# A chunked delta-rule decoder layer: the 32 level in 32x32 tiles, no products with a zero state, and the output projection inside the delta stage

**Profiler page.** How to read it: one execution, slowest core, us unless ns; L and a number is a source line. 1 busy time by engine, 2 the same in 40 slices (tenths; PEclk the granted TensorE clock), 3 DMA queues, 4 the chain that set the end, 5 groups by cost and what they waited for, 6 DMA issues and landing times. The chain is left out here.

```text
span 1249.8 us, 18897 instructions
## 1 busy us (share of the span) xinstructions
PE 1071.2 (86%) x6423; PEld 860.1 (69%) x6424; DVE 635.7 (51%) x1479; ACT 474.3 (38%) x1031; POOL 412.1 (33%) x270
## 2 busy tenths in 40 slices
PE   5999979861989999999789999778978633999996
PEld 5455545442989999999779999667757431767764
DVE  4334894961477498322323333227778540555554
ACT  4676656531544555555322222224414100122221
POOL 1476556552245445445101100134220113122222
PEclk9999989875989999999989999979989756999999
DMA  5367648457975876775111111094000083011110
GB/s 178 120 242 262 211 155 315 175 213 238 300 239 187 268 214 201 252 218 177 62 58 51 50 50 34 13 365 132 1 0 1 0 264 125 23 33 31 31 31 1
DMA packets 116633, 172.40 MB, mean 138 GB/s; under 512 B 61521, under 2 KB 83924, under 8 KB 114390
## 3 DMA queue, kind: packets, MB, share of 16 engines
q1 hardware_dynamic: 114694, 167.30, 40.4%
q0 software_dynamic: 1872, 4.22, 1.0%
HBM read 107.54 MB, written 64.86 MB: 138 GB/s over the span
## 5 line engine op out<-in xcount | busy, mean ns | idle before, releaser
L511 PE MATMUL pj_p<-pj_w_qkv,pj_n_t 128*128 128x512 f32 x384 | 177.5, 613 | 9.3 <-ACT pj_act L470 9.3
L511 PEld LDWEIGHTS pj_p<-pj_w_qkv,pj_n_t 128*128 128x128 f32 x384 | 72.8, 197 | 91.9 <-issue 78.8
L1963 PE MATMUL ex_h_ps<-expert_w,ex_x_t 128*128 x184 | 84.5, 603 | 1.5 <-issue 1.0
L1982 PE MATMUL ex_y_ps<-ex_w,ex_h_t 128*128 x368 | 83.3, 379 | 2.2 <-DVE ex_h_t L2138 2.2
L1020 POOL TENSOR_TENSOR dl_decay<-dl_gb,mask_far 128x1024 f32<-128x1024 f32 x16 | 37.9, 2370 | 141.1 <-DVE dl_attn_t L967 102.4
L470 ACT ACTIVATE pj_act<-pj_p 128x512 f32<-128x512 f32 x96 | 54.2, 595 | 61.4 <-PE pj_p L511 61.3
L1982 PEld LDWEIGHTS ex_y_ps<-ex_w,ex_h_t 128*128 128x128 f32 x368 | 68.2, 190 | 11.2 <-issue 2.9
L1270 POOL TENSOR_TENSOR ff_rstd<-ff_var,ff_half 128x1 f32<-128x1 f32 x32 | 17.3, 541 | 169.7 <-DVE ff_var L1215 169.7
L414 POOL TENSOR_TENSOR pj_rn<-pj_rn,pj_half 128x16 f32<-128x16 f32 x16 | 46.5, 2905 | 81.0 <-DVE pj_rn L386 80.6
L1135 PE MATMUL ff_at<-ffn_Wo,ff_o_t 128*128 128x256 f32 x256 | 60.7, 392 | 9.5 <-DMA ff_o_t<-o_dram 8.8
L2138 DVE TENSOR_SCALAR ex_h_t<-ex_ht,ex_b_now 128x128 f32<-128x128 f32 x184 | 49.7, 343 | 33.1 <-PE ex_ht L1974 30.1
(11 more groups left out here) (277 smaller groups left out, 2357.8 us busy)
## 6 DMA issues: line engine op xcount, KB each, us to landing
qkv_dram<-pj_act SPq DMA_DIRECT2D x16, 1536.0 KB, 5.8
pj_decay<-grow_dram SPq DMA_DIRECT2D x16, 512.0 KB, 4.5
kt_dram<-pj_k_t SPq DMA_DIRECT2D x16, 512.0 KB, 6.5
at_dram<-pj_a_t SPq DMA_DIRECT2D x16, 512.0 KB, 2.9
dl_gb<-grow_dram SPq DMA_DIRECT2D x16, 512.0 KB, 4.5
dl_k_t<-kt_dram SPq DMA_DIRECT2D x16, 512.0 KB, 5.5
dl_q_in<-qkv_dram SPq DMA_DIRECT2D x16, 512.0 KB, 6.3
dl_a_t<-at_dram SPq DMA_DIRECT2D x16, 512.0 KB, 6.9
```

Source lines behind the costliest of these rows:

```text
L511: last = nc.tensor.matmul(proj[(6 * n + c) % 4][:], n_t[:, n, k, :], w_qkv[:, k, j * 512:(j + 1) * 512], start=(k == 0), stop=(k == KD - 1))
L1963: last = nc.tensor.matmul(ps_h[i][:], x_t[:, k, :], w1[:, ds(e, 1), k, i * 512:(i + 1) * 512].rearrange("p o f -> p (o f)"), start=(k == 0 ...
L1982: last = nc.tensor.matmul(ps_y[:], h_t[:, f, :], w2[:, ds(e, 1), f, :].rearrange("p o d -> p (o d)"), start=(f == 0), stop=(f == FT - 1))
```

**Old kernel.**

| What | us |
|---|---|
| Median of 3 runs (lowest, highest) | 1248.35 (1246.66, 1249.27) |
| Profiled execution, its own time | 1251.58 |
| Its span | 1249.8 |
| TensorE matmuls busy, over the span | 1071.2 (86%) |
| VectorE, ScalarE, GpSimd busy | 635.7, 474.3, 412.1 |
| `attn`, L1135, x256 instructions | 60.7 |
| First feed-forward product, L1153, x512 | 59.9 |
| Second feed-forward product, L1163, x256 | 58.0 |
| `x32`, `t10`, `t32`: L738, L748, L755, x256 each | 33.6, 11.0, 32.0 |
| `k_state`, `q_state`, `new_state`: L781, L802, L811, x256 each | 32.8, 32.8, 31.3 |
| TensorE in the projection stage waits for ScalarE's L470, VectorE's L374, GpSimd's L416 | 9.3, 8.2, 6.6 |
| TensorE in the delta stage waits for VectorE's L952 before `solve_rhs` | 6.1 |

**Computes.**

```python
def _L0_attn_ref(x, Wq, Wk, Wv, Wb, Wa, Wo, ln1_w, ln1_b, ln2_w, ln2_b, W1, b1, W2, b2):
    H, K, V = 8, 128, 128                      # b, t = 4, 512; D = 256; F = 1024
    n = layernorm(x, ln1_w, ln1_b)
    q = l2norm(silu(n @ Wq).reshape(b, t, H, K))
    k = l2norm(silu(n @ Wk).reshape(b, t, H, K))
    v = silu(n @ Wv).reshape(b, t, H, V)
    beta, alpha = sigmoid(n @ Wb), sigmoid(n @ Wa)
    # for each t: S = a_t (I - b_t k k^T) S + b_t v k^T ;  o_t = S^T q_t ;  S starts at zero
    o = gdn_recurrence(q, k, v, alpha, beta).reshape(b, t, H * V) @ Wo
    x = x + o
    h = layernorm(x, ln2_w, ln2_b)
    return x + (gelu(h @ W1 + b1) @ W2 + b2)

x = _layernorm(x + _L0_attn_ref(x, ...))       # then cross-attention, then experts
```

**Change tried.** Four things are changed. The 32 level uses 32x32 quarters of the array: only the blocks needed are stored, loaded and multiplied, and the separate product `t10` and its copy are gone. Chunks that open a batch skip the products with the state, chunks that close one do not make a new state, and `keep` is gone. The output projection with its residual addition runs in the delta stage, a chunk behind, and its result stays on the chip in `x1_all`. The solve's steps in the projection stage are dealt out as twelve pieces over four turns, not three pieces over three turns. With these, loads of the delta stage have semaphores of their own and another order.

```diff
 # project_stage
-        a_t = [sb(f"a_t{u}", [P, H, P]) for u in range(2)]
+        a_top = [sb(f"a_top{u}", [P, 2, H, BS]) for u in range(2)]
+        a_low = [sb(f"a_low{u}", [P, H, P // 2]) for u in range(2)]
...
-                if n in (5, 9):
-                    load_blocks((n - 5) // 4)
-                if n in (11, 16):
-                    store_solved((n - 11) // 5)
+                if n in (5, 11):
+                    load_blocks(n // 6)
+                if n in (11, 17):
+                    store_solved(n // 6 - 1)
...
-                lo, hi = (0, 10, 20, BS - 1)[part:part + 2]
+                lo, hi = (0, 2, 5, 7, 9, 12, 15, 17, 20, 23, 25, 28, BS - 1)[3 * turn + part:3 * turn + part + 2]
...
-                        nc.vector.tensor_tensor(a_t[m % 2][:, g * GH:(g + 1) * GH, :], kk[g][:],
-                                                decay[m % DECAYS][:, g * GH:(g + 1) * GH, :], ALU.mult).then_inc(at_ready, 1)
+                        nc.vector.tensor_tensor(a_top[m % 2][:, :, mine, :].rearrange("p b h i -> p h b i"),
+                                                kk[g][:, :, TOP].rearrange("p h (b i) -> p h b i", i=BS),
+                                                decay[m % DECAYS][:, mine, TOP].rearrange("p h (b i) -> p h b i", i=BS),
+                                                ALU.mult).then_inc(at_ready, 1)
+                        nc.vector.tensor_tensor(a_low[m % 2][:, mine, :], kk[g][:, :, LOW], decay[m % DECAYS][:, mine, LOW],
+                                                ALU.mult).then_inc(at_ready, 1)
 # delta_stage, loads
+                sp.dma_start(q_in[u][:], qkv_dram[rows, 0:HW].rearrange("p (h d) -> p h d", h=H)).then_inc(q_loaded[u], 16)
+                sp.dma_start(gb[u][:], grow_dram[n * H:(n + 1) * H, :].partition_broadcast(P)).then_inc(gb_loaded[u], 16)
+                sp.dma_start(k_t[u][:], kt_dram[rows, :].rearrange("p (h t) -> p h t", h=H)).then_inc(kt_loaded[u], 16)
...
-                sp.dma_start(a_t[u][:], at_dram[rows, :].rearrange("p (h t) -> p h t", h=H)).then_inc(done, 16)
-                sp.dma_start(dsel[u][Q0, :, 0, :], solved(1, n, 0)).then_inc(done, 16)
-                sp.dma_start(dsel[u][Q2, :, 1, :], solved(1, n, 2)).then_inc(done, 16)
+                sp.dma_start(a64[u][TOP, :, :],
+                             at64_dram[n * 64:(n + 1) * 64, :].rearrange("p (h i) -> p h i", h=H)).then_inc(at_loaded[u], 16)
+                for i, mine in enumerate((a01[u][Q0, :, :], a23[u][Q2, :, :])):
+                    sp.dma_start(mine,
+                                 at32_dram[(2 * n + i) * BS:(2 * n + i + 1) * BS, :].rearrange("p (h i) -> p h i", h=H)
+                                 ).then_inc(at_loaded[u], 16)
...
-            sp.wait_ge(zeros, ZEROS)
 # delta_stage, TensorE
                 for h in range(H):
-                    last = nc.tensor.matmul(l32[:, h, :, :], a_t[n % 2][:, h, :], dsel[n % 2][:, h, :, :],
+                    nc.tensor.matmul(l32[Q1, h, :], a01[n % 2][Q0, h, :], ltop[n % 2][Q0, h, Q0],
+                                     start=True, stop=True, skip_group_check=True)
+                    last = nc.tensor.matmul(l32[Q3, h, :], a23[n % 2][Q2, h, :], ltop[n % 2][Q2, h, Q0],
                                             start=True, stop=True, skip_group_check=True)
...
+            def t32(n):
+                pe.wait_ge(y32_ready, n + 1)
+                pe.wait_ge(tri_loaded[n % 2], 16 * NB * (n // 2 + 1))
+                diag = tinv_t[n % 2]
+                for h in range(H):
+                    nc.tensor.matmul(l32[Q1, h, :], diag[Q1, h, Q1], y32[Q1, h, :],
+                                     start=True, stop=True, skip_group_check=True)
+                    nc.tensor.matmul(l32[Q2, h, :], y32[Q3, h, :], diag[Q3, h, Q3],
+                                     start=True, stop=True, skip_group_check=True)
+                    last = nc.tensor.matmul(l32[Q0, h, :], y32[Q1, h, :], diag[Q1, h, Q1],
+                                            start=True, stop=True, skip_group_check=True)
+                last.then_inc(t32_done, 1)
...
+            def project(n):
+                if n == 0:
+                    pe.wait_ge(wo_loaded, 16)
+                pe.wait_ge(o_copied, 2 * n + 2)
+                for h in range(H):
+                    last = nc.tensor.matmul(at, o_sb[:, h, :], wo[:, h, :], start=(h == 0), stop=(h == H - 1),
+                                            skip_group_check=True)
+                last.then_inc(at_done, 1)
...
             for n in range(NT):
                 more = n + 1 < NT
-                k_state(n)
+                if not first(n):
+                    k_state(n)
                 t64(n)
-                q_state(n)
                 if more:
                     q_transposes(n + 1)
+                if n:
+                    project(n - 1)
                 solve_rhs(n)
                 if more:
                     x32(n + 1)
                     kq_products(n + 1)
-                new_state(n)
+                if not first(n):
+                    q_state(n)
+                if not final(n):
+                    new_state(n)
+                if more:
+                    t32(n + 1)
                 outputs(n)
                 if more:
-                    t10(n + 1)
-                    t32(n + 1)
                     x64(n + 1)
+            project(NT - 1)
 # delta_stage, VectorE
+            def residual(n):
+
+                if n == 0:
+                    dve.wait_ge(b2_loaded, 16)
+                dve.wait_ge(at_done, n + 1)
+                nc.vector.tensor_tensor(x1_all[:, n, :], at, x_all[:, n, :], ALU.add).then_inc(x1_ready, 1)
+                dve.wait_ge(x1_ready, n + 1)
+                nc.vector.tensor_tensor(x_all[:, n, :], x_all[:, n, :], b2[:], ALU.add).then_inc(xb_ready, 1)
+                dve.wait_ge(xb_ready, n + 1)
+                nc.vector.tensor_tensor(x_all[:, n, :], x_all[:, n, :], x1_all[:, n, :], ALU.add).then_inc(base_ready, 1)
...
-                right_side(n)
-                if more:
+                if not first(n):
+                    right_side(n)
+                if more and not first(n + 1):
                     q_decayed(n + 1)
+                if n:
+                    residual(n - 1)
                 solve_part(n, 0)
 # ffn_stage, TensorE and VectorE
                 ffn1(n)
-                if has(n, 2):
-                    attn(n + 2, u)
                 if has(n, 1):
                     z_transposes(n + 1)
                 ffn2(n)
...
+            def before_ffn(n):
+                moments(0, n, tile_of(x1_all, n))
                 if not (isinstance(n, int) and n == 0):
                     dve.wait_ge(zt_done, n)
+                nc.vector.tensor_scalar(z[:], tile_of(x1_all, n), rstd[0][:], shift[0][:], ALU.mult, ALU.add).then_inc(z_ready, 1)
...
             def step(n, u):
+                if has(n, 1):
+                    before_ffn(n + 1)
                 after_ffn(n, u)
-                if has(n, 2):
-                    after_attn(n + 2, u)
```

More of the change, by code:

```diff
@@ L129, in project_stage @@
     x_all = x_rows[:, :, 0:D]
-    qkv_dram, grow_dram, kt_dram, at_dram, blocks_dram, solved_dram = (
-        scratch[c] for c in ("qkv", "grow", "kt", "at", "blocks", "solved"))
+    qkv_dram, grow_dram, kt_dram, at32_dram, at64_dram, blocks_dram, solved_dram = (
+        scratch[c] for c in ("qkv", "grow", "kt", "at32", "at64", "blocks", "solved"))
     ORDER = (2, 3, 0, 1, 4, 5)
@@ L565, in _, with delta_stage, first, final @@
                     key_products(m)
-def delta_stage(nc, a, ident, scalars, mask_far, ffn_weights, scratch, o_dram):
-    qkv_dram, grow_dram, kt_dram, at_dram, blocks_dram, solved_dram = (
-        scratch[c] for c in ("qkv", "grow", "kt", "at", "blocks", "solved"))
+def delta_stage(nc, a, ident, x_rows, x1_all, scalars, mask_far, ffn_weights, scratch):
+    qkv_dram, grow_dram, kt_dram, at32_dram, at64_dram, blocks_dram, solved_dram = (
+        scratch[c] for c in ("qkv", "grow", "kt", "at32", "at64", "blocks", "solved"))
+    x_all = x_rows[:, :, 0:D]
+    wo, b2 = ffn_weights["Wo"], ffn_weights["b2"]
+    def first(n):
+        return n % CB == 0
+    def final(n):
+        return n % CB == CB - 1
+    def later(n):
+        return n - (n + CB - 1) // CB
+    def passing(n):
+        return n - n // CB
+    def inner(n):
+        return later(n) - n // CB
+    def key_loads(n):
+        return sum(not final(m) for m in range(n % 2, n + 1, 2))
     with ExitStack() as ctx:
@@ L638, in load_early @@
                     sp.wait_ge(x64_done, n - 1)
-                    sp.wait_ge(kg_ready, n - 1)
                     sp.wait_ge(far_ready, n - 1)
+                    if later(n - 1):
+                        sp.wait_ge(kg_ready, later(n - 1))
+                rows = slice(n * P, (n + 1) * P)
+                sp.dma_start(q_in[u][:], qkv_dram[rows, 0:HW].rearrange("p (h d) -> p h d", h=H)).then_inc(q_loaded[u], 16)
```

(86 more changed lines are left out.)

319 lines of the change are left out of this document (140 added, 179 removed).

**Estimate beforehand.** TensorE was taken to bound the delta and feed-forward stages, with z a new limit in the latter. Terms 13 - 5 - 21 - 4 - 5 - 8 = -30 us, plus a few for overlap, gave 1215 us, 1199 to 1231 likely.

**After the run.** Run time went down by 4.5%.

The kernel after the change takes 1191.93 us (median of 4 runs, 1190.13 to 1195.62) beside 1248.76 us for the kernel before in the same comparison: a ratio of 0.9552, 95% interval 0.9525 to 0.9579, 56.8 us less. The profiled executions have spans of 1188.3 and 1249.8 us, so the two traces differ by 61.5 us: the one after is the fastest of its four runs, the one before is slower than its median.

What follows compares the result with a forecast made beforehand.

Steps and rivals of the forecast that it cites:

- TensorE bounds the delta stage: Delta stage: a chunk of 128 rows takes about 18.6 us of TensorE with almost no wait.
- The 32 level takes 3.1 us a chunk in place of 4.3: Delta stage: 32 + 48 small instructions replace 1.8 + 0.6 + 1.9 us of TensorE, -1.2 us a chunk.
- a few more: Small tiles on different quarters of the array may overlap, gaining a few us beyond the summed -30.
- The output projection: 3.5 us a chunk in the delta stage: Delta stage: the projection comes in at 3.5 us of TensorE a chunk, +56 us.
- -4 for the missing load: Start of the feed-forward stage: no output has to come back from memory, -4 us.
- A feed-forward tile takes 9.0 us, since z (the normalized input of the first product) becomes the limit: Feed-forward stage: transposes wait for z behind VectorE, so a tile gains 1.7 us, not 3.5; -21 us over the stage.
- Some 5 of the 6.5 us of waits for the right side go: Delta stage: the projection fills the place where TensorE waited for the right side, -5 us.
- The smaller pieces save 8 us in the projection stage: Projection stage: smaller solve pieces spare some TensorE waits for ScalarE (9.3) and VectorE (8.2) and the halved clock, -8 us.
- The delta stage starts 5 us earlier, with the first loads in another order: Delta stage's start: TensorE waited 25.6 us for a load; queries now come alone and first, with fewer bytes, -5 us.
- State, later stages.: Delta stage: twelve state products of 2.0 us fall away, -24 us; state, gates and later stages are otherwise unchanged.

**Why the prediction had the direction and missed the size.**

The forecast was 1215 us, with 1199 to 1231 likely; the kernel takes 1191.93. Faster was right, the gain of 33 us was too small: it is 56.8.

**The main cause of the gain is the 32 level in 32x32 products.** With that level's products put back into their old shapes and all else as after (on stand-in data, so without the joined blocks in the result), the kernel took 1240.56 us: 48.6 us of the 56.8. Next come the products with the zero state: put back as twelve blocks they cost 20.5 us. The output projection's move gave nothing (the kernel with it put back took 1183.67 us, some 8 less), nor did the smaller solve pieces (1192.06 us with the old ones). These single differences sum to 61 us and not to 56.8; the kernel before differed by 3 us between the comparisons, and what one part is worth can depend on the others.

**"TensorE bounds the delta stage": right.** Both kernels with TensorE work put back became slower by about all of that work: 48.6 us for a level that takes 4.20 us a chunk and not 1.26, 47 us over 16 chunks, and 20.5 for twelve blocks of about 1.9 us.

**"The 32 level takes 3.1 us a chunk in place of 4.3": the step that failed most.** It takes 1.26, 16 x 1.84 = 29 us less than I summed; I priced the 80 small instructions one behind the other. The prediction named overlap between quarters, but only as "a few more". It has two parts. Overlap: with the products of each quarter issued together and not alternating, same instructions, the kernel took 1209.99 us, 18.1 more, and the level 2.46 us a chunk. Price: I took 39 ns an instruction from a block of sixteen (0.62 us to the next start); inside a block of one quarter the sixteen start 33 ns apart, and the remaining 0.1 us is paid once a block, ahead of the large products. (32 + 48) x 33 ns is 2.64 us; 2.46 is measured, since the last instructions of one quarter still run beside the first of the next. The Trainium skill, "TensorE: Matmul & The Clock Gate", Part 3: Packing small matmuls, says that products on different 32x32 tiles of the array run concurrently, about 4 ns apart; the trace agrees, with starts at 434.73, 434.74 and 434.74. By that rule each of the two blocks is priced by its sixteen instructions on one tile and not by all of them; with the 33 ns of the row, that is an estimate of 2 x 16 x 33 ns = 1.1 us a chunk, and 1.26 is measured with the changes of shape.

**The output projection: 3.5 us a chunk in the delta stage, right; what its move takes out of the feed-forward side, miscounted.** It takes 3.46 us from its start to the next. But I took it out of the feed-forward stage's loop alone. In the kernel before two more projections stood ahead of that loop, the first at half pace (6.18 us), after a wait of 8.8 for the outputs from memory. From the last `outputs` of the delta stage to the first feed-forward product 22.40 us became 12.19, a whole projection included: -10.2, where my sum has -4 for the missing load and +3.5 for the last projection.

**"A feed-forward tile takes 9.0 us, since z (the normalized input of the first product) becomes the limit": right.** A tile in the middle of the stage takes 9.07, with TensorE waiting 1.5 us a tile for z, and the stretch lost 23.8 us, forecast 21. This is also why the move did not pay: the feed-forward stage lost 3.5 us of TensorE work a tile and became only 1.7 us a tile shorter, while the delta stage took the 3.5 less the waits that it covered. Beside the kernel with the projection put back, the delta stage takes 39.5 us more, the way from it to the first feed-forward product 7.9 less and the feed-forward stage 25.4 less. The limit is one of order: `x1_all` is complete before this stage starts, but VectorE computes the z of a tile behind the normalization of an earlier tile's output. No run here computes it earlier. That the projection covers TensorE's wait for VectorE's right side (the input of `solve_rhs`) is true (0.8 us after, 7.7 with the projection put back), but too little.

**"Some 5 of the 6.5 us of waits for the right side go": right, and undercounted.** Behind the longest of them, 4.71 us, TensorE's blocks ran long in the kernel before (timeline of TensorE: start, duration, engine, line, count; then the window of these blocks: length, busy time of PE, PEld, DVE, ACT, POOL with counts, granted clock, DMA share, GB/s):

```profile
366.36 3.75 PE L791 MATMUL dl_u<-dl_v_in,dl_tinv_t 128*128 128x128 f32 x16 [4.71 <-DVE dl_v_in L952]
369.90 3.52 PE L738 MATMUL dl_l<-dl_dsel,dl_a_t 128*128 128x64 f32 x16
373.21 3.08 PE L730 MATMUL dl_q<-dl_q_t,dl_k_t 128*128 128x128 f32 x16
...
366.00:374.00 8.00, 7.64 (x36) 7.67 (x37) 4.44 (x10) 1.72 (x4) 0.00 (x0) 0.50 0.21 30
```

The three took 1.95, 1.90 and 2.00 us elsewhere. The granted clock was 1.00 until TensorE fell idle for the 4.71 us, and 0.50 in this window: 1.2 and not 2.4 GHz. From the first start to the next block it is 9.8 us and not 5.4, some 4.4 us more for one wait, gone after (granted clock 1.00 from 340 to 580 us). On the other hand the chunks that open a batch, which now have no product with the state, have small new waits for ScalarE's copies, 3.2 us in all.

**"The smaller pieces save 8 us in the projection stage": wrong.** With the old pieces the kernel took 1192.06 us, the same. The last block of key products starts at 280.12 us, before at 277.30. The first piece of each group now stands ahead of the copies of k in VectorE's order, and waits there for transfers (waits of VectorE in the kernel after, 100 to 290 us: total, times, longest):

```profile
DVE pj_upper L340 <- DMA solved_dram<-pj_lower: 13.7, 1, 13.7
...
DVE pj_outer L118 <- DMA pj_blocks<-blocks_dram: 10.1, 1, 10.1
```

Behind these TensorE waits 6.85 and 3.32 us for k. With the old pieces put back, TensorE waits less for k (11.2 us, 25.7 after) and more for GpSimd (8.0, none after) and ScalarE (6.6, 1.0 after): 25.8 us and 26.7. The waits changed their names and nearly kept their sum.

**"The delta stage starts 5 us earlier, with the first loads in another order": right as a distance.** From the last key products to the first `x32` 30.64 us became 25.64; the later end of the projection stage took 2.8 of it.

**State, later stages.** For the twelve products with the state -24 us was forecast; put back, they cost 20.5. The unchanged later stages differ by 4.2 us between the two traces, with nearly the same waits, but some blocks ran slower in one than in the other (one block 4.65 us before, 3.01 after); I put that down to no part of the change.

**What cancelled.** By stretches, forecast against what the two traces show: up to the first `x32` -13 and -2.2 us; from there to the last `outputs` +4 and -21.1; on to the first feed-forward product 0 and -10.2; that stage -21 and -23.8; the rest 0 and -4.2. The gain of the first stretch was forecast 11 us too large, that of the others 42 us too small in all, so the total missed by less than its parts.

**Open:** why the level gives 24 us alone and 48.6 in the finished kernel. Alone, in the kernel before, it opened waits (right side 13.4 us for 6.1, a transfer of 5.6) and left the clock low behind them. With the projection put back the finished kernel has 7.7 us of the first and none of the second. The smaller loads and their own semaphores may be the reason; no run changed those alone.

**What to carry to other kernels.**

Price a block of small products by the longest row of them on one tile of the array, not by their number, and issue them so that neighbours use different tiles: here the order alone was worth 18 us. When work is moved between two stages, ask what fills the gap it leaves: a stage whose TensorE work shrinks can become a chain through the other engines and give only half back. Saved TensorE time shows up in full only if nothing waits behind it: put alone into the kernel before, this level gave 24 us and not 48.6, and new waits opened. And a wait that goes away is no gain by itself: the background work cut into smaller pieces removed the waits for two engines and lengthened those for a third by as much.

**What was not expected of the hardware.**

In the kernel after, three products of 32x32 started within 0.01 us and kept the pace of one, 33 ns a triple (the first of the sixteen triples starts at 434.73, the last at 435.23), although two of the three read the same rows of the array (`t32` reads partitions 32 to 63 in both). The Trainium skill, "TensorE: Matmul & The Clock Gate", Part 3: Packing small matmuls, says that weight loads overlap running products only where the row groups differ; here two products with one row group and different columns show no such cost: the pairs of `x32`, on two row groups, keep the same 33 ns, and so does one tile alone. The measurement decides.

In the projection stage two of the solve's instructions on VectorE, which take 0.42 us elsewhere, lasted as long as a large instruction of GpSimd that was under way (start, duration, engine, line; kernel after):

```profile
238.86 3.01 POOL L416 TENSOR_TENSOR pj_rn<-pj_rn,pj_half 128x16 f32<-128x16 f32 x1 [6.46 <-DVE pj_rn L383]
...
239.58 0.42 DVE L118 TENSOR_TENSOR pj_outer<-pj_blocks,pj_upper 128x252 f32<-128x252 f32 x1
...
241.94 3.61 POOL L418 TENSOR_TENSOR pj_act<-pj_act,pj_rn 128x2048 f32<-128x2048 f32 x1
242.62 3.21 DVE L118 TENSOR_TENSOR pj_outer<-pj_blocks,pj_upper 128x256 f32<-128x256 f32 x1
245.51 2.52 POOL L423 TENSOR_TENSOR pj_decay<-pj_decay,mask_far 128x1024 f32<-128x1024 f32 x1
245.87 2.45 DVE L121 TENSOR_TENSOR pj_upper<-pj_upper,pj_outer 128x256 f32<-128x256 f32 x1
248.35 0.42 DVE L118 TENSOR_TENSOR pj_outer<-pj_blocks,pj_upper 128x255 f32<-128x255 f32 x1
```

The solve's instructions at 242.62 and 245.87 take 3.21 and 2.45 us, each ending 0.3 us after GpSimd's, then 0.42 again. That is 4.8 us in one turn, and TensorE waits 3.37 us for k behind it. The Trainium skill, "SBUF — State Buffer", SBUF: two separate sides, says of the port pair that VectorE and GpSimd share that the first to start holds it for its whole instruction and the other is blocked, where VectorE reads two inputs from SBUF and GpSimd reads SBUF. The trace agrees for these two instructions of GpSimd. It does not for a third: under the power at 238.86, on 128x16 elements, which the trace gives 3.01 us and which also reads SBUF, five of the solve's instructions kept their 0.42 us. The measurement decides: not every instruction of GpSimd holds VectorE up. With the old pieces put back other instructions of the solve were stretched in the same way (the products on 128x220 and 128x240 elements took 2.03 and 2.05 us on average), so smaller pieces did not get out of GpSimd's way.
